# Local attention in a software pipeline: the product with the values is issued half a step later, and the values' projection follows it

## The diff under test

In the step of tile `a`, `values(o, 0)` and `values(o, 1)` leave their place behind the key projection and stand behind the scores of `t` and the second product of the hidden layer; the values' projection (now of the tile `t`, three back, not two) comes after them. ACT's copies of those products follow: `outputs(o)` goes from the start of its step to behind the exponentials, and then come the copy of the values and those of the turned probabilities. The query projection no longer waits for this step's copies of the outputs, and the first turned heads now wait for the previous step's copies of the probabilities. The last hidden chunk moves to just before the scores. ACT gets a one-element Gelu behind the exponentials in steps of seq 0. POOL takes the sums of squares and the layer norm's deviation earlier and the second half of the heads' normalisation later, behind the first half of the probabilities. The values' weights are rounded and split one step later at the start of a layer. The transfers are ordered anew to fit: the rotation tables are loaded one pair further ahead, and the two loads of the hidden layer's weights go between the two tiles of a pair. `warm` has two columns, for Exp and Gelu, and `gelu_warmed` is a new semaphore.

```diff
@@ -683,9 +683,10 @@
             if round_kq is not None:
                 round_kq(l)
             both(l * POS, 0)
+            step(Tile(l * POS + 1, 0, 1))
             if round_v is not None:
                 round_v(l)
-            both(l * POS + 1, 1)
+            step(Tile(l * POS + 1, 1, 1))
 
         step(Tile(-1, 1))
         first_pairs(0)
...
@@ -865,7 +873,15 @@
                     pool.wait_ge(k_sum, m.index + 1)
                     pool.wait_ge(q_sum, m.index + 1)
                     normalise(m, 0)
-                    normalise(m, 1)
+                if a.live:
+                    pool.wait_ge(k_turned, a.index + 1)
+                    add_turned(a, 0, k_sum)
+                    pool.wait_ge(k_squared, a.index * 2 + 2)
+                    halve_squares(0, k_halved)
+                    pool.wait_ge(q_squared, a.index * 2 + 2)
+                    halve_squares(1, q_halved)
+                if a.seq == 0 and f.live:
+                    inverse_deviation(f)
                 if nxt.live:
 
                     if isinstance(nxt.pair, int) and nxt.pair < POS // 2:
...
@@ -878,19 +894,6 @@
                     nc.gpsimd.tensor_tensor(hi[:, :], whole, one[:, :].to_broadcast([P, P]),
                                             ALU.mult).then_inc(x_rounded, 1)
                     pool.wait_ge(x_rounded, nxt.index + 1)
-                if a.live:
-                    pool.wait_ge(k_turned, a.index + 1)
-                    add_turned(a, 0, k_sum)
-                if nxt.live:
-                    nc.gpsimd.tensor_tensor(lo[:, :], whole, hi[:, :].bitcast(F32),
-                                            ALU.subtract).then_inc(x_split, 1)
-                if a.live:
-                    pool.wait_ge(k_squared, a.index * 2 + 2)
-                    halve_squares(0, k_halved)
-                    pool.wait_ge(q_squared, a.index * 2 + 2)
-                    halve_squares(1, q_halved)
-                if a.seq == 0 and f.live:
-                    inverse_deviation(f)
                 if t.live:
 
                     pool.wait_ge(sum_chain, t.index * 4 + 2)
...
@@ -898,6 +901,13 @@
                     nc.gpsimd.tensor_tensor(pn[:, 0:8, :], exponents(0),
                                             er[:, 0:8].unsqueeze(2).to_broadcast([P, 8, KEYS]),
                                             ALU.mult).then_inc(p_ready[0], 1)
+                elif m.live:
+                    normalise(m, 1)
+                if nxt.live:
+                    nc.gpsimd.tensor_tensor(lo[:, :], whole, hi[:, :].bitcast(F32),
+                                            ALU.subtract).then_inc(x_split, 1)
+                if m.live and t.live:
+                    normalise(m, 1)
                 if a.live:
                     pool.wait_ge(q_turned, a.index + 1)
                     add_turned(a, 1, q_sum)
...
@@ -987,7 +997,7 @@
                 last.then_inc(pv_done, 1)
 
             def step(a):
-                v, t, o = a.lag(2), a.lag(3), a.lag(4)
+                t, o = a.lag(3), a.lag(4)
                 w, f, g = a.back(2), a.back(3), a.back(3)
                 first_half, second_half = a.seq == 0, a.seq == 1
                 if a.live:
...
@@ -996,31 +1006,19 @@
                     pe.wait_ge(w_split, a.layer * W_CHUNKS + 2)
                     wait(pe, k_squared, a.index * 2)
                     wait(pe, k_turned, a.index)
-                    wait(pe, v_out, (a.index - 2) * 2)
+                    wait(pe, v_out, (a.index - 3) * 2)
                     for j in range(2):
                         project(a, j, j).then_inc(k_done, 1)
-                if o.live:
-
-                    pe.wait_ge(v_shifted[o.seq], (o.pair + 1) * 16)
-                    pe.wait_ge(q_squared, so_far(a) * 2)
-                    pe.wait_ge(q_turned, so_far(a))
-                    values(o, 0)
-                    values(o, 1)
-                if second_half and g.live:
-
-                    pe.wait_ge(gelu_done, g.pair + 1)
-                    columns = (slice(0, TWO), slice(TWO, 2 * TWO))
-                    hidden(1, NCH - 1, LAST_BANK, columns[0])
-                    hidden(0, NCH - 1, LAST_BANK, columns[1]).then_inc(last_done, 1)
                 if t.live:
                     pe.wait_ge(k_hat, t.index * 2 + 1)
+                    wait(pe, pt_out, t.index * 2 - 1)
                     turn_heads(t, 0, 0).then_inc(tk_done, 1)
                     pe.wait_ge(q_hat, t.index * 2 + 1)
+                    wait(pe, pt_out, t.index * 2)
                     turn_heads(t, 1, 0).then_inc(tq_done, 1)
 
                 def project_q(j):
-                    if o.live:
-                        pe.wait_ge(o_out, o.index * 2 + j + 1)
+                    wait(pe, o_out, o.index * 2 + j - 1)
                     if j == 0:
                         wait(pe, q_squared, a.index * 2)
                         wait(pe, q_turned, a.index)
...
@@ -1049,17 +1047,17 @@
                     for b in range(2):
                         last = turn(bank(LN_BANK)[:, b * P:(b + 1) * P], xm[f.par][:, b, 0:P])
                     last.then_inc(ln_in, 1)
+                if second_half and g.live:
+
+                    pe.wait_ge(gelu_done, g.pair + 1)
+                    columns = (slice(0, TWO), slice(TWO, 2 * TWO))
+                    hidden(1, NCH - 1, LAST_BANK, columns[0])
+                    hidden(0, NCH - 1, LAST_BANK, columns[1]).then_inc(last_done, 1)
                 if t.live:
                     pe.wait_ge(tk_out, t.index * 2 + 2)
                     scores(t, 0)
                     pe.wait_ge(tq_out, t.index * 2 + 2)
                     scores(t, 1)
-                if v.live:
-                    pe.wait_ge(w_split, (v.layer + 1) * W_CHUNKS)
-                    pe.wait_ge(k_squared, so_far(a.lag(-1)) * 2)
-                    pe.wait_ge(k_turned, so_far(a.lag(-1)))
-                    for half in range(2):
-                        project(v, half, 4 + half).then_inc(v_done, 1)
                 if second_half and g.live:
                     pe.wait_ge(w2_in, (g.layer + 1) * 32)
                     pe.wait_ge(u_ready, g.pair + 1)
...
@@ -1068,6 +1066,25 @@
                         last = nc.tensor.matmul(bank(Y2_BANK)[:, 0:TWO], w2[0:m, c, :], u[0:m, c, :],
                                                 start=(c == 0), stop=(c == NCH - 1))
                     last.then_inc(y2_done, 1)
+                if o.live:
+
+                    pe.wait_ge(v_shifted[o.seq], (o.pair + 1) * 16)
+                    pe.wait_ge(q_squared, so_far(a.lag(-1)) * 2)
+                    pe.wait_ge(q_turned, so_far(a.lag(-1)))
+                    values(o, 0)
+                if first_half and f.live:
+                    pe.wait_ge(xn_ready, f.pair + 1)
+                    for b in range(2):
+                        last = turn(bank(LN_BANK)[:, TWO + b * P:TWO + (b + 1) * P], xn[:, b, :])
+                    last.then_inc(xn_turned, 1)
+                if o.live:
+                    values(o, 1)
+                if t.live:
+                    pe.wait_ge(w_split, (t.layer + 1) * W_CHUNKS)
+                    pe.wait_ge(k_squared, so_far(a.lag(-1)) * 2)
+                    pe.wait_ge(k_turned, so_far(a.lag(-1)))
+                    for half in range(2):
+                        project(t, half, 4 + half).then_inc(v_done, 1)
 
                 def mix_heads(part):
                     for h2 in range(4 * part, 4 * part + 4):
...
@@ -1076,11 +1093,6 @@
                                                 start=(h2 == 0), stop=(h2 == PAIRS - 1))
                     return last
 
-                if first_half and f.live:
-                    pe.wait_ge(xn_ready, f.pair + 1)
-                    for b in range(2):
-                        last = turn(bank(LN_BANK)[:, TWO + b * P:TWO + (b + 1) * P], xn[:, b, :])
-                    last.then_inc(xn_turned, 1)
                 if t.live:
                     probabilities(t, 0)
                 if first_half and f.live:
...
@@ -1154,16 +1166,8 @@
                                             bias=col(b1_all[0:m, 1, c, :], f.layer))
 
             def step(a):
-                v, t, o = a.lag(2), a.lag(3), a.lag(4)
+                t, o = a.lag(3), a.lag(4)
                 f, g = a.back(3), a.back(3)
-                if o.live:
-                    if o.seq == 0:
-                        wait(act, wo_done, o.pair)
-                    outputs(o, 0)
-                    outputs(o, 1)
-                if a.seq == 1 and g.live:
-                    act.wait_ge(last_done, g.pair + 1)
-                    gelu(g, NCH - 1, LAST_BANK, slice(0, TWO)).then_inc(gelu_last_done, 1)
                 if t.live:
                     wait(act, k_halo, t.index - 1)
                     wait(act, s_done, t.index * 2)
...
@@ -1177,13 +1181,16 @@
                 if t.live:
                     keys_out(t, 1)
                     queries_out(t, 1)
+                if a.seq == 1 and g.live:
```

(53 more changed lines are left out.)

## The computation

```python
def attn_layer(x, Wqkv, qs, ksc, Wo):                 # 16 heads of 64, DIM 128
    q, k, v = jnp.split(x @ Wqkv, 3, -1)
    q, k, v = (sh(q), sh(k), sh(v))                   # (b, heads, n, 64)
    q = l2norm(q) * qs
    k = l2norm(k) * ksc
    q = q * cos * scale + rotate_half(q) * sin * scale
    k = k * cos * inv + rotate_half(k) * sin * inv
    out = local_attention(q, k, v)                    # windows of 32 queries, 64 keys, masked softmax
    return out.transpose(0, 2, 1, 3).reshape(b, n, INNER) @ Wo

def ffn_layer(x, g, bln, W1, b1, W2, b2):
    xn = (x - mu) / jnp.sqrt(var + 1e-05) * g + bln
    a, gate = jnp.split(xn @ W1 + b1, 2, -1)
    return a * jax.nn.gelu(gate, approximate=False) @ W2 + b2

for i in range(DEPTH):                                # 6
    x = attn_layer(shift_tokens(x), Wqkv[i], q_scale[i], k_scale[i], Wo[i]) + x
    x = ffn_layer(shift_tokens(x), ln_g[i], ln_b[i], W1[i], b1[i], W2[i], b2[i]) + x
```

## The kernel as it stood

| | |
|---|---|
| time, median of 3 runs | 2217.2 us (2216.13 to 2219.28) |
| profiled execution | 2219.02 us, span 2216.7 us, mean granted PE clock 0.934 |
| PE busy | 1785.8 us (81%) |
| PE weight loads busy | 1390.9 us (63%) |
| DVE busy | 1543.7 us (70%) |
| POOL busy | 1463.6 us (66%) |
| ACT busy | 1374.9 us (62%) |
| DMA, hardware queue | 12.4% of 16 engines |

### Profiler output for the unedited kernel

One profiled execution on the slowest core, in us unless ns is written; L12 is line 12 of the kernel. 1 busy time (PEld: TensorE's weight loads), 2 busy tenths in 40 slices (PEclk: granted clock), 3 DMA queues, 4 the chain that ended last, 5 costly groups with the idle time before them and its releaser, 6 DMA issues. The chain is left out here.

```text
span 2216.7 us, 51057 instructions
## 1 busy us (share of the span) xinstructions
PE 1785.8 (81%) x18608; PEld 1390.9 (63%) x18608; DVE 1543.7 (70%) x2890; ACT 1374.9 (62%) x2438; POOL 1463.6 (66%) x1497
## 2 busy tenths in 40 slices
PE   6746888878888878888878888878888878888885
PEld 2234666766666656666657666656666667666663
DVE  5966677677676677677667677677677677677644
ACT  3024666666766766766766666666676666676762
POOL 3939767667767657767657767757767667667721
PEclk9967999999999999999999999999999999999997
DMA  4001110111111012110111110102110111110100
GB/s 116 0 5 51 32 32 26 29 32 63 42 31 31 24 33 63 42 31 24 31 32 64 42 31 24 31 23 73 39 34 24 31 29 38 42 31 24 30 28 20
DMA packets 48083, 78.91 MB, mean 36 GB/s; under 512 B 13428, under 2 KB 32258, under 8 KB 47810
## 3 DMA queue, kind: packets, MB, share of 16 engines
q1 hardware_dynamic: 47938, 76.94, 12.4%
HBM read 25.80 MB, written 1.05 MB: 12 GB/s over the span
## 5 line engine op out<-in xcount | busy, mean ns | idle before, releaser
L1255 DVE TENSOR_TENSOR kq<-PS,turn_tab 128x1024 f32<-128x1024 f32 x192 | 235.2, 1225 | 435.9 <-PE PS L928 417.1
L848 POOL TENSOR_TENSOR kq<-kq,inv 128x512 f32<-128x512 f32 x384 | 396.7, 1065 | 144.2 <-DVE inv L1281 144.2
L841 POOL TENSOR_TENSOR sqr<-sqr 128x512 f32<-128x512 f32 x192 | 244.8, 1277 | 160.5 <-ACT sqr L1112 160.4
L1146 ACT ACTIVATE pT<-PS 64x512 f32<-64x512 f32 x384 | 227.8, 593 | 156.0 <-PE PS L931 151.5
L835 POOL TENSOR_TENSOR kq<-kq,kq_sin 128x512 f32<-128x512 f32 x192 | 244.2, 1272 | 106.9 <-DVE kq_sin L1255 102.5
L926 PE MATMUL PS<-w_hi,x_hi 128*128 128x512 f32 x576 | 271.0, 470 | 48.7 <-DVE w_lo L1422 29.5
L931 PE MATMUL PS<-ident,pn 128*128 128x128 f32 x768 | 138.7, 310 | 183.0 <-POOL pn L898 136.7
L1117 ACT ACTIVATE o_T<-PS 128x512 f32<-128x512 f32 x192 | 109.7, 601 | 259.5 <-PE PS L983 259.5
L836 POOL TENSOR_TENSOR kq<-kq,kq_sin 128x512 f32<-128x512 f32 x192 | 244.3, 1272 | 0.0
L931 PEld LDWEIGHTS PS<-ident,pn 128*128 128x128 f32 x768 | 96.7, 156 | 233.1 <-POOL pn L898 167.6
L1112 ACT ACTIVATE sqr<-PS 128x512 f32<-128x512 f32 x384 | 208.8, 596 | 50.4 <-DVE kq_sin L1255 47.9
(11 more groups left out here) (139 smaller groups left out, 3813.4 us busy)
## 6 DMA issues: line engine op xcount, KB each, us to landing
vs<-vn SPq DMA_DIRECT2D x96, 384.0 KB, 3.4
vs<-vn SPq DMA_DIRECT2D x94, 128.0 KB, 2.3
wkq<-in_Wqkv SPq DMA_DIRECT2D x12, 512.0 KB, 5.1
rope_in<-in_rope SPq DMA_DIRECT2D x48, 128.0 KB, 3.1
w_v<-in_Wqkv SPq DMA_DIRECT2D x6, 512.0 KB, 6.7
w_o<-in_Wo SPq DMA_DIRECT2D x6, 512.0 KB, 4.3
w<-in_W SPq DMA_DIRECT2D x6, 341.0 KB, 4.7
X<-in_x SPq DMA_DIRECT2D x2, 512.0 KB, 5.0
```

Of the source, the lines that this page charges most:

```text
L841: nc.gpsimd.tensor_tensor(part[:, :, 0:HALF], part[:, :, 0:HALF], part[:, :, HALF:DH], ALU.add).then_inc(done, 1)
L848: nc.gpsimd.tensor_tensor(part, part, by.unsqueeze(2).to_broadcast([P, 8, DH]), ALU.mult).then_inc(hat, 1)
L1146: last = nc.scalar.activation(pT[rows, 4 * half:4 * half + 4, :, wi, :], bank(S_BANK + half)[rows, :].rearrange("p (g h i) -> p g h i", h= ...
L1255: return nc.vector.tensor_tensor(dst, src, wide(turn_tab[a.par][:, n, c, :]), ALU.mult)
```

## Forecast, written ahead of the run

No engine alone bounds it: PE is 81% busy, the rest a loop of latencies. Steps of 19.7 and 19.5 us make a pair about 39.2 us, 1.7 less; times 48 saves 80 us, giving 2137 us, range 2080 to 2190.

## Measured

Change in run time: -0.91%.

The changed kernel takes 2197.56 us (median of 4 runs, 2195.51 to 2198.11) against 2216.84 us before: ratio 0.9909, 95% interval 0.9892 to 0.9927. It is 19 us or 0.9% faster, where 80 us were forecast.

The account below looks back on a forecast made before the run.

Parts of the forecast that it names:

- The product with the values goes into the hole where PE waits for the probabilities: On PE: about 2.1 us of product moves into the idle time for the probabilities, some 4 us a pair.
- the 2.3 us of idling: PE, from seq 1 to seq 0: idle time said to be lost ahead of the next key projection.
- the sum: Per pair: steps of 19.7 us against 20.9 and 19.5 against 20.1, so about 39.2 us, 1.7 less.
- the gain of 2.1 us of work: PE, from seq 1 to seq 0: work added ahead of the next key projection, 2.1 us.
- the two steps: Parts of a pair: seq 0 step 20.9 us now, 19.7 after; seq 1 to seq 0 20.1 now, 19.5 after.
- The way from key projection to scores of seq 0: From seq 1 to seq 0, next key projection to the scores: said to shorten by about 0.4 us.
- ACT's row of copies: ACT in seq 0, full queue from the second exponential: 12.1 us, behind some 7.6 from scores to exponential.
- The table load: ACT: the 1.28 us Gelu table load leaves its place just ahead of the key copies.
- The slower side: Whole kernel: strongest way to a slower result, 0.5 us more a step over 96 steps, 2265 us; chance of slower 0.10.
- ACT's late copies of the probabilities: ACT: copies behind outputs and values, awaited by the first turned heads, push each step back 0.5 us.

## Looking back

### Why the prediction was wrong

**The main cause.** The kernel came out 19 us faster and not 80 because the change made a new wait, which the forecast didn't have. Moving the values' projection one tile later puts its end at the end of the work that now fills PE's hole: scores, hidden product, product with the values, projection. POOL may round the next tile's x into its buffer only when that very projection has read the old x, because there are four buffers, so that tiles four apart share one: in the step of tile `a` it prepares tile `a + 1` and needs the buffer of `a - 3`, which is the tile now projected in the same step (in the kernel before it was projected one step earlier). And POOL's new order puts this rounding ahead of the first half of the probabilities. So the probabilities, for which PE waits, wait for PE. From the projection's end to the first turned probabilities stand the rounding (0.40 us), the product that makes `pn` (1.04 us) and the semaphores between them: 2.0 us of idle PE in each of the two steps of a pair, and the work filled in ahead of it doesn't shorten them.

Four runs show it. With the rounding put behind the probabilities, the changed kernel took 2016.05 us. With the rounding left there but the projection put ahead of the product with the values, it took 1996.24 us. One wait added to that kernel, which holds the rounding again until the product has ended, brought it to 2140.21 us: 144 of the 201 us; the rest is a second, smaller cost of the order on PE, which waits 10.4 us in 300 for the layer norm's rows in the changed kernel and 0.5 us where the projection stands ahead of the product. POOL's new order in the kernel before, where the projection was made a step earlier, took 2220.99 against 2218.8 us. Neither part does harm alone; the two together cost 181 to 201 us, more than twice what was forecast as the whole gain.

**"The product with the values goes into the hole where PE waits for the probabilities": right, but the hole moved with it.** The hole was treated as a fixed time after the scores, and it was asked only whether the exponentials, sums and reciprocals are early enough. They are: in the changed kernel the reciprocals ended 2.6 and 2.7 us before the rounding could start, and POOL stood idle 4.27 and 4.50 us ahead of it. The step that failed is that POOL's queue was not followed from the reciprocals to the product: its instruction order and the wait `v_done` were in the diff's context and in the code. So the 2.3 us of idling that the sum took off between the scores of seq 1 and the next key projection were not lost: PE idles 1.98 us there. PE's idle time in 300 us came out at 45.7 us against 46.0.

**PE's clock was left out of the sum.** The profile before had one fall to 1.2 GHz in such a pair, worth 1.7 us, and the forecast took the pair's matmuls as they stood. In the changed kernel, with its holes of 2 us, it stayed: the output product took 5.31 us, not 3.62. With the wait gone the same pair has neither hole nor fall. It isn't tied to each hole: with one wait added to the kernel with the projection first, the same idle time of 1.97 us was followed by an output product of 3.62 us in one stretch, and other pairs had two falls. The Trainium skill, "TensorE: Matmul & The Clock Gate", section "HAM oscillation — how this bites in real kernels", describes kernels that fall back to the lower clock again and again because waits come between bursts of matmuls; the traces here agree in that, with 59 periods at a lower clock before, 43 after, and 19 and 11 in the two kernels in which the wait doesn't hold the probabilities.

**The way of a pair, piece by piece.** With the scores as marks and the first key projection between them (us); "projection first" is the changed kernel with the values' projection ahead of the product with the values:

| stretch | before | after | projection first |
|---|---|---|---|
| scores (seq 1) to key projection | 12.48 | 15.83 | 12.22 |
| key projection to scores | 7.80 | 5.97 | 5.97 |
| scores (seq 0) to key projection | 11.79 | 12.89 | 10.69 |
| key projection to scores | 8.81 | 6.02 | 6.85 |
| pair | 40.88 | 40.71 | 35.73 |

In the first row the forecast had the loss of 2.3 us of idling and the gain of 2.1 us of work, 12.48 - 2.3 + 2.1 = 12.28, and without the wait it measures 12.22; with it come 1.98 us of hole and 5.31 - 3.62 = 1.69 us of clock. The change did bring what it could bring in the second and fourth rows, 1.8 and 2.8 us a pair, together 4.6, and lost 3.4 and 1.1 in the first and third. That is the small difference in the middle of the program. The forecast put the two steps at 20.9 and 20.1 us before; from scores to scores they are 20.60 and 20.28, so it shared the pair out wrongly between them, with nearly the right sum.

**Two gains were sized too small, and it didn't show.** The way from key projection to scores of seq 0 was said to shorten by 0.4 us; it shortened by 1.8, where the product with the values and its copies had stood in it. ACT's row of copies from the second exponential of seq 0 to the next scores was put at 12.1 us, behind 7.6 from scores to exponential; they are 1227.20 - 1216.84 = 10.4 us and 7.2 us with the projection first, mainly because the scores of the first half begin behind the second key copy and don't wait for the last query copies (1.2 us). So a pair was forecast at 39.2 us, and without the wait it is 35.7: the gain was 5.2 us a pair and not 1.7, and 5.0 of it were taken back by what the sum had no term for: the wait on POOL, the fall of the clock and PE's wait for the layer norm's rows. The two errors have opposite signs. That the forecast had the right sign is luck: what held the time back was not ACT's queue, it was POOL's.

**The table load** was named among what leaves the way to the key copies. The sum counted it again in ACT's row, and rightly: with the projection first it stays in the same unbroken row of ACT, so its place brings nothing, and the same kernel without the early Gelu is even 13 us faster (1983.42 against 1996.24 us).

**The slower side** was argued by ACT's late copies of the probabilities, which were to push each step back by 0.5 us (2265 us). PE's wait for them is absent from the changed kernel's list of waits, and in the two kernels in which the probabilities aren't held it is 3.3 and 5.3 us in 300.

**Where the 19 us are from.** Over the last three tiles' scores the lead grows from 16.3 to 23.6 us. In the first of these steps there is no next tile to round any more, so the new wait doesn't exist, and the step takes 15.36 us against 19.45 before. The lead was 6.8 us after the first layer. In the second to fourth layers the lead goes up towards the end of the layer, where some pairs have no fall of the clock, and is lost again at the start of the next; why the start of a layer is slower than before was not tried. Over the whole program the missing share of the clock fell by 26 us (114 to 88), more than the whole gain; how much of the 19 us is owed to that stays open.

### What to carry to other kernels

When work moves later in a software pipeline, look up every buffer whose last reading it delays, and where in another engine's order the reuse of that buffer stands: whatever comes behind it in that queue is now late as well. A hole in the busiest engine is filled only if what ends the hole doesn't hang, by any engine's queue, on the filling; if it does, the hole moves back by the same amount, and either the reuse goes behind the urgent work or the work that frees the buffer goes first in the filling. Holes on PE also cost through the granted clock, so look at its level in the matmuls behind a hole before and after the change.

### What was not expected of the hardware

- The clock's falls are not fixed by the length of one hole. With holes of 1.95 to 2.03 us in both steps of the pair, one and the same execution had pairs of 40.79 us with two falls and pairs of 37.51 us with none, for several pairs on end; a fall costs 1.7 us of missing clock and slowed 16 matmuls of the output product from 3.62 to 5.31 us.
- An operation of one element on ACT, 0.20 us in the trace, costs about that on a full queue: without it a pair in the middle took 35.54 us and not 35.73, and the kernel, with 48 of them left out, 13 us less.
